# Three edits of an eight-core transformer kernel: PSUM banks of the last stage, layout of attention's output, order of the stage between the attentions

### What does this kernel compute?

```python
def _attn(x, gamma, w_qkv, w_out):              # 8 heads of 128, causal
    xn = x / max(norm(x), 1e-12) * 1024**0.5 * gamma
    q, k, v = split(einsum('bnc,fc->bnf', xn, w_qkv))
    attn = softmax(causal(q * 128**-0.5 @ k.T))
    return einsum('bnf,cf->bnc', attn @ v, w_out)

def _L0_ffn_ref(lhs, rhs):                       # int8 product, one scale per row and per column
    q_lhs = clip(round(lhs / lhs_scale), -127, 127)
    q_rhs = clip(round(rhs / rhs_scale), -127, 127)
    return (q_lhs @ q_rhs) * lhs_scale * rhs_scale

def _L1_ffn_ref(x, ...):                         # three blocks, 1024 wide
    h = x
    for blk in range(3):
        y = _qlora_linear(h, 2 * blk)
        y = gelu(_layernorm(y))
        h = _qlora_linear(y, 2 * blk + 1) + h
    return h

# x is (8, 4096, 1024) float32; ln is a layernorm without weights
x = x + ln(_attn(ln(x), gamma0, w_qkv0, w_out0))
x = x + ln(_L0_ffn_ref(ln(x), rhs))
x = x + ln(_attn(ln(x), gamma1, w_qkv1, w_out1))
x = x + ln(_L1_ffn_ref(ln(x), ...))
```

### What does the change do?

In the last stage the first five layers rotate through six banks (4, 5, 6, 0, 1, 2) and, for the last eight blocks of each two groups, through three; an item's first block waits for its input block by block (`ready`); the result of odd groups goes to new tiles `zh` in the space of `hT`, so that a tile is reused later. `ao` is laid out as [round, partition, head, 256 rows], so that a load of a round has rows of 4 KB in place of 512 B, and a store has rows of 512 B in place of 1 KB. The loads of `W[4]`, `W[5]` and the bias row move from the start of the projection to the start of the last stage. In the stage between, TensorE does `f0(2R-3)` ahead of the turns and the second part of the first head ahead of the quantised turns; ScalarE takes the squares of the finished rows behind the first head's part and the residual's squares; VectorE scales the first product ahead of `dve_spread`, and turns the tiles out of PSUM at the end of the round's products.

```diff
--- before.py
+++ after.py
@@ -309,6 +309,9 @@
                   for i in range(6)]
         at = [("KQ", 0), ("KQ", 8192), ("KQ", 16384), ("KQ", 24576), ("WQ", 0), ("WQ", 8192), ("WK", 0), ("WK", 8192)]
         self.hT = [P(f"hT{i}", [128, 8, 512], BF16, *at[i]) for i in range(8)]
+
+        self.zh = {f: [P(f"zh{f}_{t}", [128, 1024], F32, at[f - 1][0], at[f - 1][1] + 4096 * t) for t in range(2)]
+                   for f in range(1, 8, 2)}
         self.yS = [P(f"yS{i}", [128, 8, 512], BF16, "WK", 16384 + 8192 * i) for i in range(2)]
         self.sqb = [P(f"sqb{i}", [128, 512], BF16, "WK", 32768 + 1024 * i) for i in range(4)]
         self.rs = [P(f"rs{i}", [128, 512], F32, "WK", 36864 + 2048 * i) for i in range(2)]
@@ -351,6 +354,12 @@
     def turned(self, b):
 
         return self.ps[:, b, :].bitcast(BF16)
+
+    def out(self, f, t):
+
+        if f % 2 == 0:
+            return self.zf[t][:]
+        return self.zh[f][t][:] if t < 2 else self.zf[t - 2][:]
 
     def res(self, st, t):
 
@@ -568,14 +577,15 @@
         if i - 3 in QEND:
             hq = QEND[i - 3]
             e.wait_ge(S.on, 64 * l + hq + 1)
-            e.dma_start(out=heads[hq // 8, :, 512 * (hq % 8):512 * (hq % 8) + 512], in_=M.ot[hq % 2][:]).then_inc(od[hq % 2], 16)
+            e.dma_start(out=heads[2 * (hq % 8):2 * (hq % 8) + 2, :, hq // 8, :].rearrange("r p t -> p r t"),
+                        in_=M.ot[hq % 2][:].rearrange("p (r t) -> p r t", r=2)).then_inc(od[hq % 2], 16)
 
 
 def load_heads(e, M, S, io, l, R):
 
     n = 16 * l + R
     need(e, S.zm, 2 * (n - 1))
-    e.dma_start(out=M.ao[R % 2][:], in_=io[f"ao{l}"].rearrange("h p t -> p h t")[:, :, 256 * R:256 * R + 256]).then_inc(
+    e.dma_start(out=M.ao[R % 2][:], in_=io[f"ao{l}"][R]).then_inc(
         (S.ap0, S.ap1)[R % 2], 16)
 
 
@@ -630,9 +640,6 @@
     load(2)
     load(3)
     load(4)
-    for n in (4, 5):
-        e.dma_start(out=M.W[n][:], in_=io["wfold"][n].rearrange("(a p) o -> p a o", p=128)).then_inc((S.Wd4, S.Wd5)[n - 4], 16)
-    e.dma_start(out=M.bbc[:], in_=io["brows"][5:6, :].broadcast_to([128, D])).then_inc(S.bbd, 16)
     for t in range(32):
         e.wait_ge(S.x1, 32 + t + 1)
         e.dma_start(out=io["xr"][tile_rows(t), :], in_=M.x3[t % 5][:]).then_inc(xo[t % 5], 16)
@@ -651,6 +658,9 @@
         need(e, out[n % 2], 16 * (n // 2))
         e.dma_start(out=M.xf[n % 2][:], in_=io["xr"][tile_rows(n), :]).then_inc(xf[n % 2], 16)
 
+    for n in (4, 5):
+        e.dma_start(out=M.W[n][:], in_=io["wfold"][n].rearrange("(a p) o -> p a o", p=128)).then_inc((S.Wd4, S.Wd5)[n - 4], 16)
+    e.dma_start(out=M.bbc[:], in_=io["brows"][5:6, :].broadcast_to([128, D])).then_inc(S.bbd, 16)
     load(0)
     load(1)
     for n in range(32):
@@ -949,16 +959,16 @@
             f0(2 * R - 4)
         if R < 16:
             pe_project(e, M, S, 0, 2 * R + 1)
+        if 2 <= R < 18:
+            f0(2 * R - 3)
         if 3 <= R < 19:
             for t in (2 * R - 6, 2 * R - 5):
                 need(e, S.te, min(t + 3, 32))
                 pe_turn(e, M, S, 32 + t, M.xn[t % 2])
-        if 2 <= R < 18:
-            f0(2 * R - 3)
+        first_head(R, 1)
         if 1 <= R < 17:
             quantised(2 * R - 2)
             quantised(2 * R - 1)
-        first_head(R, 1)
     for a in range(4):
         pe_first_bound(e, M, S, 1, a)
 
@@ -999,6 +1009,12 @@
     return 8 * sum(1 for x in range(n) if last_item(x)[2] < 5)
 
 
+def y_bank(y):
+
+    p = y % 80
+    return (4, 5, 6, 0, 1, 2)[p % 6] if p < 72 else 4 + p % 3
+
+
 Y_OWNER = []
 for _n in range(48):
     if last_item(_n)[2] < 5:
@@ -1006,6 +1022,8 @@
         _o = first_ordinal(_n) if _f else second_ordinal(_n)
         Y_OWNER += [(_f, 8 * _o + _oc + 1) for _oc in range(8)]
 
+Y_BEFORE = [max([x for x in range(y // 80 * 80 - 8, y) if x >= 0 and y_bank(x) == y_bank(y)], default=None) for y in range(len(Y_OWNER))]
+
 
 def pe_last(e, M, S):
     def stats(m, oc):
@@ -1014,6 +1032,13 @@
         if oc == 0:
             need(e, S.yln, m)
         mm(e, M.bank(7), M.mean128[:], M.sqb[oc % 4][:], oc == 0, oc == 7).then_inc(S.yst)
+
+    def ready(n, k, j):
+
+        if k in (2, 4):
+            e.wait_ge(S.de, 8 * second_ordinal(n - 2) + j + 1)
+        if k % 2 == 1:
+            e.wait_ge(S.yg, 8 * first_ordinal(n - 2) + j + 1)
 
     W = (S.Wd0, S.Wd1, S.Wd2, S.Wd3, S.Wd4, S.Wd5)
     e.wait_ge(S.ue, 96)
@@ -1024,26 +1049,30 @@
         behind = last_item(n - 1)[2] % 2 == 0 if n else False
         before = first_ordinal(n - 1) if behind else 0
         e.wait_ge(W[k], 16)
-        if k in (2, 4):
-            e.wait_ge(S.de, 8 * (second_ordinal(n - 2) + 1))
-        if k % 2 == 1:
-            e.wait_ge(S.yg, 8 * (first_ordinal(n - 2) + 1))
         for oc in range(8):
             if k < 5:
                 y = y_groups(n) + oc
-                if y >= 3:
-                    first, count = Y_OWNER[y - 3]
+                if Y_BEFORE[y] is not None:
+                    first, count = Y_OWNER[Y_BEFORE[y]]
                     e.wait_ge(S.ae if first else S.de, count)
+                elif y >= 80:
+                    e.wait_ge(S.fz, 8 * (y // 80))
                 src = M.hT[g] if k % 2 == 0 else M.yS[s]
                 for j in range(NF):
-                    inst = mm(e, M.bank(4 + y % 3), M.W[k][:, j, tile_rows(oc)], src[:, j, :], j == 0, j == NF - 1)
+                    if oc == 0:
+                        ready(n, k, j)
+                    inst = mm(e, M.bank(y_bank(y)), M.W[k][:, j, tile_rows(oc)], src[:, j, :], j == 0, j == NF - 1)
                 inst.then_inc(S.yy)
             else:
                 tile, half = 4 * g + oc // 2, oc % 2
                 if half == 0:
                     need(e, S.fz, tile - 1)
+                if oc == 0 and s == 0:
+                    e.wait_ge(S.ae, 8 * (first_ordinal(n - 2) + 1))
                 out = M.bank(2 * (tile % 2) + half)
                 for j in range(NF):
+                    if oc == 0:
+                        ready(n, k, j)
                     mm(e, out, M.yS[s][:, j, tile_rows(oc // 2)], M.W[k][:, j, 512 * half:512 * half + 512], j == 0, False)
                 for j in range(4):
                     inst = mm(e, out[:, tile_rows(j)], M.hT[g][:, 4 * half + j, tile_rows(oc // 2)], M.ident[:], False, j == 3)
@@ -1178,20 +1207,20 @@
             e.activation(M.st("sd3", a - 6, 2), M.st("v3", a - 6, 2), AF.Sqrt).then_inc(S.m2)
         if R < 16:
             act_project(e, M, S, squares, 0, a)
+        first_head(R, 0)
+        if R < 16:
+            residual(a)
         if 3 <= R < 19:
             for t in (a - 6, a - 5):
                 e.wait_ge(S.x2, 32 + t + 1)
                 squares(e, M.x1[t % 8][:], M.st("ss4", t), S.o2, 32 + t + 1)
-        first_head(R, 0)
-        if R < 16:
-            residual(a)
-        if 3 <= R < 19:
             act_roots(e, M, S, 1, R - 3)
         if 2 <= R < 18:
             product(a - 4)
         if R < 16:
             act_project(e, M, S, squares, 0, a + 1)
             residual(a + 1)
+        first_head(R, 1)
         if 1 <= R < 17:
             for t in (a - 2, a - 1):
                 e.wait_ge(S.tp, t + 1)
@@ -1248,7 +1276,7 @@
 
         c = 4 * (f % 2)
         e.wait_ge(S.ft, f + 1)
-        e.activation(M.zf[t][:], M.zf[t][:], AF.Identity, bias=M.st("nm3", c + t), scale=M.st("r3", c + t)).then_inc(S.fi)
+        e.activation(M.out(f, t), M.out(f, t), AF.Identity, bias=M.st("nm3", c + t), scale=M.st("r3", c + t)).then_inc(S.fi)
 
     behind_at = {2: (0, 1), 3: (2,), 4: (3, 4), 5: (5, 6), 6: (7,)}
     projection_done(e, S)
@@ -1260,7 +1288,7 @@
             if k in (0, 2, 4):
                 y = y_groups(n) + oc
                 e.wait_ge(S.yy, y + 1)
-                e.activation(M.yS[s][:, oc, :], M.bank(4 + y % 3), AF.Identity, bias=M.bcol[:, k, oc:oc + 1]).then_inc(S.ae)
+                e.activation(M.yS[s][:, oc, :], M.bank(y_bank(y)), AF.Identity, bias=M.bcol[:, k, oc:oc + 1]).then_inc(S.ae)
             if final and oc == 1:
                 finish_root(last_item(n - 1)[0])
             if final and 2 <= oc < 6:
@@ -1273,7 +1301,7 @@
         if k == 5:
             for t in range(4):
                 e.wait_ge(S.fz, 4 * g + t + 1)
-                squares(e, M.zf[t][:], M.st("ssz", 4 * (g % 2) + t), S.fsq, 4 * g + t + 1)
+                squares(e, M.out(g, t), M.st("ssz", 4 * (g % 2) + t), S.fsq, 4 * g + t + 1)
 
 
 
@@ -1619,23 +1647,26 @@
                 x = M.x1[t % 8]
                 at(e.scalar_tensor_tensor(x[:], M.z[t % 2][:], M.st("r3", t), x[:], ALU.mult, ALU.add,
                                           accum_out=M.st("sx2", t)), S.dv, own.n).then_inc(S.x2)
-            dve_spread(e, M, S, own, 1, R - 3, (S.x2, 32 + b + 2))
         if R == 2:
             e.wait_ge(S.qld, 32)
         if 2 <= R < 18:
+            if R >= 3:
+                e.wait_ge(S.x2, 32 + a - 4)
             product(a - 4)
         if 3 <= R < 19:
```

(32 more changed lines are left out.)

### Where does the old version spend its time?

One profiled execution on the slowest core, in us unless ns is written; L12 is line 12 of the kernel. 1 busy time (PEld: TensorE's weight loads), 2 busy tenths in 40 slices (PEclk: granted clock), 3 DMA queues, 4 the chain that ended last, 5 costly groups with the idle time before them and its releaser, 6 DMA issues.

```text
span 3662.9 us, 55172 instructions; the slowest of 8 cores (3638.7 to 3662.9 us)
## 1 busy us (share of the span) xinstructions
PE 3139.9 (86%) x17501; PEld 1445.4 (39%) x17840; DVE 1634.3 (45%) x3034; ACT 2103.7 (57%) x2701; POOL 670.9 (18%) x729
## 2 busy tenths in 40 slices
PE   5899999999886888688988988998667999989895
PEld 3444444344332444334434434433233444444442
DVE  8433332333543666554444444434244444444442
ACT  4566666666684555455656566678433555555635
POOL 3312211211201333321121121121011001020202
PEclk9999999999998899899999999999888999999998
DMA  7100100000343333142243233225564002020202
GB/s 220 53 18 16 34 21 13 28 21 21 85 73 115 105 116 110 47 111 85 78 104 84 75 97 81 71 79 159 167 215 155 1 19 74 1 92 1 92 1 81
DMA packets 182674, 276.40 MB, mean 75 GB/s; under 512 B 25600, under 2 KB 124032, under 8 KB 182400
## 3 DMA queue, kind: packets, MB, share of 16 engines
q1 hardware_dynamic: 182400, 272.85, 24.8%
HBM read 191.00 MB, written 81.79 MB: 74 GB/s over the span
## 4 chain that ended last, share of the span: by engine, by line
PE 60%; DVE 12%; issue 11%; ACT 8%; DMA 5%; POOL 2%; SPq 1%; DVEq 0%; POOLq 0%; ACTq 0%; another core or an unknown queue 0%
PE ps L684 59%; DMA ao<-ao 2%; ACT junk L424 2%; ACT pf L1138 1%; POOL xn L1743 1%; DMA out<-xf 1%; DVE kT L1452 1%; ACT yS L1237 1%; ACT lr L1127 1%; DVE hi L1519 1%; ACT lr L1128 1%; DMA rst<-woutT 1%; ACT pd L1144 1%; PE ps L692 1%; ACT yS L1263 1%
## 5 line engine op out<-in xcount | busy, mean ns | idle before, releaser
L1138 ACT ACTIVATE pf<-ps,negM 128x1024 bf16<-128x1024 f32 x896 | 978.6, 1111 | 502.7 <-PE ps L684 473.7
L684 PE MATMUL ps<-qT,kT 128*128 128x512 bf16 (+3 forms) x2207 | 631.2, 365 | 31.0 <-ACT pf L1138 13.3
L684 PE MATMUL ps<-xnT,wqk 128*128 128x512 bf16 x1990 | 582.0, 380 | 80.6 <-DVE kT L1452 35.2
L684 PE MATMUL ps<-pf,v 128*128 128x512 bf16 x1734 | 523.5, 381 | 4.0 <-issue 1.0
L684 PE MATMUL ps<-hT,W 128*128 128x512 bf16 x1508 | 356.8, 383 | 26.3 <-ACT yS L1263 23.2
L684 PE MATMUL ps<-wout,ao 128*128 128x512 bf16 x993 | 252.4, 409 | 94.0 <-DMA ao<-ao 75.2
L684 PEld LDWEIGHTS ps<-qT,kT 128*128 128x128 bf16 x2304 | 190.3, 98 | 339.6 <-issue 208.6
L684 PEld LDWEIGHTS ps<-xnT,wqk 128*128 128x128 bf16 x2048 | 188.9, 98 | 325.0 <-issue 141.1
L684 PE MATMUL ps<-wv,xnT 128*128 128x256 bf16 x2048 | 281.9, 275 | 22.3 <-DVE kq L1428 6.5
L1773 POOL TENSOR_SCALAR_AFFINE_SELECT pd<-pd 128x256 bf16<-128x256 bf16 x256 | 113.8, 445 | 914.9 <-ACT pd L1144 911.8
L1263 ACT ACTIVATE yS<-ps,bcol 128x512 bf16<-128x512 f32 x192 | 129.7, 679 | 248.7 <-PE ps L684 247.5
(11 more groups left out here) (175 smaller groups left out, 3976.4 us busy)
## 6 DMA issues: line engine op xcount, KB each, us to landing
xr<-x SPq DMA_DIRECT2D x64, 512.0 KB, 3.2
qw<-qwT SPq DMA_DIRECT2D x48, 512.0 KB, 4.8
sc<-scT SPq DMA_DIRECT2D x384, 64.0 KB, 3.7
stage<-wqkvT SPq DMA_DIRECT2D x40, 512.0 KB, 4.2
xp<-x SPq DMA_DIRECT2D x32, 512.0 KB, 5.9
ao<-ot SPq DMA_DIRECT2D x128, 128.0 KB, 2.1
ao<-ao SPq DMA_DIRECT2D x32, 512.0 KB, 7.4
x<-x SPq DMA_DIRECT2D x32, 512.0 KB, 4.2
```

The lines of the kernel that those rows point to most:

```text
L684: return e.matmul(out, lhs, rhs, start=start, stop=stop, skip_group_check=True)
L1138: e.activation(M.pf[f % RF][:], M.pair(b), AF.Exp, bias=bias, scale=SCALE)._wait_ge(S.sm, n + 1).then_inc(S.ex)
```

### How fast was the old version?

| what | value |
|---|---|
| the profiled execution's own time | 3664.45 us |
| its span on the slowest core (cores: 3638.7 to 3662.9) | 3662.9 us |
| TensorE busy / VectorE / ScalarE / GpSimd, share of the span | 86% / 45% / 57% / 18% |
| chain that ended last: TensorE, VectorE, issue, ScalarE, DMA | 60%, 12%, 11%, 8%, 5% |
| 1200 to 1400 us (between): TensorE busy, granted clock | 169.22 us, 0.92 |
| 2600 to 2800 us (projection): TensorE busy, granted clock, DMA share | 135.11 us, 0.87, 0.67 |
| 3000 to 3200 us (last): TensorE busy, granted clock | 182.32 us, 0.97 |
| load of `ao`, issue to landing, median: between, projection | 3.9 us, 8.1 us |
| load of `x` in the projection, store of `x`, median | 6.1 us, 6.6 us |

### Did it help?

Run time went down by 2.9%.

The changed kernel takes 3562.01 us (median), against 3671.21 us for the kernel before on the same chips; the ratio is 0.971, with a 95% interval of 0.9668 to 0.9753. The profiled executions compare as 3560.3 us of span (slowest core 2) with 3662.9 us (core 0), 102.6 us less. The ratio leaves out the slow run of each kernel (3951.59 us before; 3698.75 us after, with the cores of one die at a granted clock of 0.92).

What follows compares the result with a forecast made beforehand. TensorE was taken to bound three stages in which it also waits. Gains of 28 us (between), 26 (projection) and 30 (last stage) sum to 84 off a span of 3663, shaded to 80: 3583 us, range 3535 to 3630.

Steps and rivals of the forecast that it cites:

- the three terms: Gains forecast for the stage between the attentions (28 us), the projection (26 us) and the last stage (30 us).
- Stage between: Between the attentions: moments, xn and turns, some 8 us, leave the round's loop; 2 us less in 14 rounds, 28 us.
- Projection: Projection stage: longest wait gone (12 us) and 2 us less in each of 7 pairs of rounds (14 us), together 26 us.
- That landing: Projection: loads in 4 KB rows land in about 6 us, not 8.1; 2 us in each of 7 pairs, 14 us.
- The start: Projection's start: the longest wait, 14.9 us behind 4 MB of queued weights, should go, giving 12 us.
- the loop over two rounds: Projection: apart from the longest wait, the rest is a loop of load, projection, norm, next load; 14 us to gain.
- Last stage: Last stage: waits for banks (23.2 us) and for VectorE's final tile (15.6 us) go; 30 us taken of 63.
- gelu waits to stay or grow: Last stage: ScalarE is close to its limit, so TensorE, let ahead, meets the gelu later; its 24.4 us stay or grow.
- waits by block: Last stage: waiting for the input block by block hides up to 1.5 us of each gelu wait.
- The waits for banks: Last stage: TensorE's 23.2 us of waiting for banks should go.
- The way to the other side: ScalarE and VectorE set the round between at 25 us or more, gelu takes back the banks' gain; about 3680 us.

### Why the forecast held, and where its terms were off

The forecast was 3583 us (3535 to 3630) for a measured 3562. The direction was right, and all three stages gained as said; the three terms were off, and their errors partly cancelled: 28, 26 and 30 us were forecast, 45, 14 and 46 measured. So the sum, 84 us, came nearer to the 103 us measured than its terms did to theirs, and that is luck.

**The main cause of the outcome.** The kernel is 103 us faster by its span because TensorE waits less in stages where its own path sets the time, and falls to its low clock less often; about 30 us of it are the same matmuls at a higher clock. In the stage between the attentions the new order of all three engines took 41 us when it was the only edit (422.5 to 381.5 us). In the last stage, waiting for each block of the input instead of for all eight is worth 36 us: with that one edit undone the kernel took 3598 us instead of 3562. The six banks, with which the change is headed, were worth about 4 us of that stage at most (1.3 us in the mean of the eight cores): with three banks the kernel still took 3568 us.

**Stage between: mechanism right, size too small.** The forecast saw a loop from finished rows through moments, normalised tile and turns to the second integer product, and took 2 us off each of 14 rounds. A round fell from 23.9 to 21.2 us, in nearly all 16, and the stage by 45 us. Most of what was missing fits the low clock, which the forecast saw in the round and gave no term of its own: the second product took 4.64 us before and 3.61 us after, and the granted clock of the stage's middle rose from 0.92 to 1.00; in the mean of the eight cores TensorE's busy time in the stage fell by 15 us, from 333 to 318. The forecast took the new order as one thing. With TensorE's second product moved ahead alone the stage gained only 5 us, because the wait for the normalised tile (59.8 us) became one for VectorE's scaling of the first product (43.7 us), which still stood behind the moments. The scaling ahead of the moments, and the copies of the turned tiles behind both products, are what should free it; which of the other moves are needed, and ScalarE's share, no run shows.

**Projection: one step failed.** The forecast was that loads of attention's output in rows of 4 KB would land in 6 us and save 2 us in each pair of rounds. That landing is the step that failed. They landed in 7.4 us, and in 7.5 us with the old 512 B rows; in the middle of the stage a pair of rounds took 25.7 to 26.0 us after (2591.5, 2617.5, 2643.3) as 24.9 to 26.3 us before. Only 4 to 5 us of the 14 forecast came from the rows. The start, where 4 MB of weights no longer go ahead of the round's load, gave 7.5 to 9 us of the 12 forecast: the longest wait fell from 14.9 to 6.0 us, not to nothing. That the loop over two rounds hangs on that load was right, and its place in the queue is the lever: issued one tile earlier, it took 22 us more off the stage, in one run.

**Last stage: 30 forecast, 46 measured.** The forecast expected gelu waits to stay or grow when TensorE is let ahead by more banks, and that is what happens where it waits for the whole input: 24.4 us before, 33.4 us with six banks. It also expected waits by block to hide up to 1.5 us each, and that was about right: they took 1.9 us off a wait of 3.15 us and 1.5 us off one of 2.03 us, 21.5 us in 12. What the sum left out is that they kept the clock. With the whole input waited for, eight matmuls behind a gap of 3.15 us took 3.33 us, against 1.89 us at full clock, and behind 11 of the 12 gaps the low clock cost 1.4 to 1.7 us, a price that no row of waits shows. TensorE's waits for the final tiles, 15.6 us, went in full, but what the extra tiles are worth by themselves no run shows. The waits for banks went from 23.2 to 5.1 us and gave almost nothing, as with three banks TensorE waits less for the gelu and the squares.

**The way to the other side** that the forecast named was that ScalarE and VectorE would set the round between, once squares and moments move back. That did not come: VectorE was busy 75 to 76 and ScalarE 60 to 62 of 100 us in the middle of that stage, and TensorE 91 to 92.

### What carries over to other kernels?

When an item of work waits for a whole input that arrives in pieces, let its first product wait piece by piece: where the pieces end late, the first matmuls fill a gap that would otherwise cost itself and then, often, the clock as well. Before adding buffers, look at which wait comes next in the same item: with three banks instead of six, 13 us of waiting for banks stood in for 8 us of waiting for gelu and squares. And when an order is changed in a loop over several engines, look at each of them: one move on TensorE gave 5 us, the new order on three engines 41.

### What did the runs show that was not expected?

- The length of a single gap does not decide its price. In the last stage 8 matmuls took 3.33 us behind a gap of 3.15 us, at 1.2 GHz for the most part, and 1.89 us at 2.4 GHz behind one of 3.16 us; over eight cores the clock fell behind 70 of 94 gaps of 1.7 to 3.2 us spent waiting for the gelu. Behind gaps of 0.33 and 0.90 us it stayed up. In the projection, 16 matmuls took 6.32 us behind 5.97 us of idling and 3.61 us behind 3.10 us.
- The row size of a 512 KB load, 512 B or 4 KB, moved its median landing by 0.1 us, and the mean over eight cores by 0.4 us, in a stage where the DMA engines were busy 56 to 58% of the time.
